# Four loaded ternary tiles, softplus column steps on GpSimd, and new instruction orders in a two-layer kernel

### What does this kernel compute?

```python
# 1: gated linear recurrence
gate_x, gate_a = sigmoid(block_diag(x, ig_w) + ig_b), sigmoid(block_diag(x, ag_w) + ag_b)
log_a = -8.0 * gate_a * softplus(a_param)
a, mult = exp(log_a), sqrt(1 - exp(2 * log_a))      # mult is 1 at the first token
h_t = a_t * h_(t-1) + (x * gate_x * mult)_t          # over 256 tokens
# 2: FFN with weights looked up in a table of 16 values
w = lut[idx]                                        # gate, up: 688 x 256, down: 256 x 688
y = (silu(x @ gate.T) * (x @ up.T)) @ down.T
# 3: attention over the 256 features of a sequence
scores = einsum('bes,bfs->bef', q.T, k.T) / sqrt(8); y = (softmax(scores) @ v.T).T @ Wo
# 4: FFN with ternary weights, scaled by the mean of |w| over groups of 64, RMS norm before the projection
y = rms_norm(silu(x @ g.T) * (x @ u.T)) @ p.T        # 1024 hidden
```

### Which lines change?

The ternary load ring has four buffers (the working tiles stay at two), the gate bias and nine of ten softplus instructions on VectorE move to GpSimd (as eleven there), and the lists of all engines but SyncE are put in a new order. The moved lines of the longer lists are shown where they matter most.

```diff
-        q_b = [sb(f"q_b{i}", [P, QC], BF16) for i in range(2)]
+        QB = 4
+        q_b = [sb(f"q_b{i}", [P, QC], BF16) for i in range(QB)]
...
 # GpSimd
             def load_ternary(q):
-                i = q % 2
-                if q < 2:
-                    pool.wait_ge(idx_in[IR - 1], 16)
+                if q < QB:
+                    pool.wait_ge(idx_in[IR - 1 if q < 2 else NL - 1], 16)
                 else:
-                    pool.wait_ge(q_add, q - 1)
+                    pool.wait_ge(q_add, q - QB + 1)
...
+            def gate_bias():
+                pool.wait_ge(gate_in, 16)
+                g.tensor_scalar(bias_h[:], bias_g, 0.5, None, ALU.mult).then_inc(bh, 1)
+
+            def softplus_first():
+
+                pool.wait_ge(sp_a, 3)
+                g.tensor_scalar(sp[:, 3, :], sp[:, 2, :], 1.0, None, ALU.add).then_inc(sp_d, 1)
+                pool.wait_ge(sp_d, 1)
+                g.tensor_scalar(sp[:, 5, :], sp[:, 3, :], 1.0, 1e-30, ALU.subtract, ALU.max).then_inc(sp_d, 1)
+                g.tensor_scalar(sp[:, 7, :], sp[:, 3, :], 1.0, None, ALU.is_equal).then_inc(sp_e, 1)
+                g.tensor_scalar(sp[:, 0, :], decay_p, 0.0, None, ALU.max).then_inc(sp_e, 1)
+                pool.wait_ge(sp_e, 1)
+                g.tensor_tensor(sp[:, 7, :], sp[:, 7, :], sp[:, 2, :], ALU.mult).then_inc(sp_e, 1)
+                g.tensor_tensor(sp[:, 4, :], sp[:, 4, :], sp[:, 2, :], ALU.mult).then_inc(sp_e, 1)
+
+            def softplus_last():
+                pool.wait_ge(sp_d, 3)
+                pool.wait_ge(sp_e, 4)
+                g.tensor_tensor(sp[:, 6, :], sp[:, 6, :], sp[:, 4, :], ALU.mult).then_inc(sp_d, 1)
+                pool.wait_ge(sp_d, 4)
+                g.tensor_tensor(sp[:, 6, :], sp[:, 6, :], sp[:, 7, :], ALU.add).then_inc(sp_d, 1)
+                pool.wait_ge(sp_d, 5)
+                g.tensor_tensor(sp[:, 6, :], sp[:, 6, :], sp[:, 0, :], ALU.add).then_inc(sp_d, 1)
+
+                pool.wait_ge(sp_d, 6)
+                g.tensor_scalar(decay_2[:], sp[:, 6, :], -8.0, None, ALU.mult).then_inc(sp_d, 1)
+                g.tensor_scalar(decay_1[:], sp[:, 6, :], -4.0, None, ALU.mult).then_inc(sp_d, 1)
...
             identity()
+            gate_bias()
             head_mask()
             gate_blocks()
+            softplus_first()
+            softplus_last()
             ln_pow(1, 0)
...
 # VectorE
-            def softplus(n):
...
+            def softplus_reciprocal():
+                dve.wait_ge(sp_d, 2)
+                v.reciprocal(sp[:, 6, :], sp[:, 5, :]).then_inc(sp_d, 1)
...
             ln_var(1, 0)
+            softplus_reciprocal()
             masks(1, 0)
             masks(1, 1)
-            ln_norm_even(1, 0)
-            softplus(3)
             masks(1, 2)
             lookup_low(0)
-            softplus(4)
+            ln_norm_even(1, 0)
...
 # TensorE
             lookup(1, 0)
             lookup(1, 1)
+            lookup(1, 2)
             ln_turn(1, 0)
             ln_turn(1, 1)
-            lookup(1, 2)
+            lookup(1, 3)
+            lookup(2, 0)
             gate(0, 0)
             gate(1, 0)
...
             values(1)
-            scores(1)
             ln_turn(4, 0)
             ln_turn(4, 1)
+            scores(1)
             t_up(0, 0)
             t_up(1, 0)
             weighted(1)
             t_up(2, 0)
+            t_up(3, 0)
             attended(1)
-            t_up(3, 0)
             t_up(4, 0)
+            t_up(5, 0)
             t_down(0, 0)
-            t_up(5, 0)
-            t_up(6, 0)
             t_down(1, 0)
-            t_up(7, 0)
-            ln_turn(4, 2)
-            ln_turn(4, 3)
             t_down(2, 0)
             t_down(3, 0)
             t_down(4, 0)
             t_down(5, 0)
+            ln_turn(4, 2)
+            ln_turn(4, 3)
+            t_up(6, 0)
+            t_up(7, 0)
             t_up(0, 1)
```

More of the change, by code:

```diff
@@ L203, in per_seq @@
             return [sem(f"{name}_{b}") for b in range(SQ)]
-        x_in, q_in = per_seq("x_in"), [sem(f"q_in{i}") for i in range(2)]
+        x_in, q_in = per_seq("x_in"), [sem(f"q_in{i}") for i in range(QN)]
         idx_in = [sem(f"idx_in{i}") for i in range(NL)]
@@ L497, in ternary_abs @@
                 i = q % 2
[L498 to L499 removed]
+                act.wait_ge(q_in[q], 16)
+                if q >= 2:
+                    act.wait_ge(q_add, q - 1)
+                s.activation(q_a[i][:], q_b[q % QB][:], ACT.Abs).then_inc(q_abs, 1)
             def ternary_mean(q, j):
@@ L557, in _ @@
             ln_copy(1, 0)
+            lookup_high(1)
             gate_tanh(0, 0, 0)
+            gate_tanh(0, 1, 0)
             gate_tanh(1, 0, 0)
-            lookup_high(1)
+            ln_norm_odd(1, 1)
+            lookup_high(2)
+            decay(0, 0)
             gate_tanh(1, 1, 0)
@@ L563, in _ @@
             decay_square(1, 0)
-            gate_tanh(0, 1, 0)
-            lookup_high(2)
-            decay(0, 0)
+            ln_copy(1, 1)
             decay(1, 0)
+            lookup_high(3)
             multiplier(0)
-            lookup_high(3)
+            gate_tanh(0, 0, 1)
             ternary_abs(0)
-            ln_norm_odd(1, 1)
+            gate_tanh(0, 1, 1)
+            lookup_high(4)
+            gate_tanh(1, 0, 1)
+            gate_tanh(1, 1, 1)
+            decay(0, 1)
             ternary_mean(0, 0)
-            ln_copy(1, 1)
+            lookup_high(5)
+            ternary_abs(1)
             ternary_mean(0, 1)
[L575 to L581, removed]
+            decay(1, 1)
             decay_square(0, 1)
-            ln_copy(2, 0)
-            lookup_high(5)
             ternary_mean(1, 0)
             decay_square(1, 1)
-            decay(0, 1)
-            decay(1, 1)
+            ln_norm_odd(2, 0)
             ternary_mean(1, 1)
+            ln_copy(2, 0)
             lookup_down(0)
@@ L595, in _ @@
             f_silu(2, 0)
+            lookup_down(2)
             f_silu(3, 0)
+            f_silu(4, 0)
             ternary_out(0)
-            f_silu(4, 0)
             f_silu(5, 0)
-            lookup_down(2)
+            ternary_abs(2)
             ln_copy(2, 1)
             ternary_out(1)
-            ternary_abs(2)
+            ternary_mean(2, 0)
+            ternary_abs(3)
+            ternary_mean(2, 1)
             f_silu(0, 1)
-            ternary_mean(2, 0)
+            ternary_mean(3, 0)
             f_silu(1, 1)
+            ternary_mean(3, 1)
             ln_norm_odd(3, 0)
-            ternary_mean(2, 1)
-            ternary_abs(3)
             f_silu(2, 1)
             ln_copy(3, 0)
-            ternary_mean(3, 0)
+            ternary_out(2)
+            ternary_abs(4)
             f_silu(3, 1)
-            ternary_mean(3, 1)
-            ternary_out(2)
             qk_even(0)
+            ternary_mean(4, 0)
+            ternary_out(3)
+            ternary_mean(4, 1)
+            ternary_abs(5)
             f_silu(4, 1)
-            ternary_out(3)
             f_silu(5, 1)
@@ L637, in _ @@
             t_silu(0, 0)
-            ternary_out(5)
+            t_silu(1, 0)
+            t_high(0, 0)
             t_square(0, 0)
+            t_square(1, 0)
+            t_high(1, 0)
             pb_copy(1)
-            t_high(0, 0)
-            t_silu(1, 0)
             t_silu(2, 0)
-            t_high(1, 0)
-            t_square(1, 0)
+            t_silu(3, 0)
             t_high(2, 0)
             t_square(2, 0)
-            t_silu(3, 0)
+            t_high(3, 0)
+            t_square(3, 0)
             t_silu(4, 0)
-            t_square(3, 0)
-            t_high(3, 0)
+            t_silu(5, 0)
+            t_square(4, 0)
             t_high(4, 0)
-            t_square(4, 0)
-            t_silu(5, 0)
+            t_high(5, 0)
+            t_square(5, 0)
+            ln_copy(4, 1)
             t_silu(6, 0)
-            t_square(5, 0)
-            t_high(5, 0)
+            t_silu(7, 0)
+            t_high(6, 0)
             t_square(6, 0)
-            t_high(6, 0)
-            t_silu(7, 0)
-            ln_copy(4, 1)
+            t_silu(0, 1)
+            t_square(7, 0)
             t_high(7, 0)
-            t_square(7, 0)
-            t_silu(0, 1)
             t_silu(1, 1)
+            t_square(0, 1)
             t_high(0, 1)
-            t_square(0, 1)
             t_square(1, 1)
@@ L933, in _ @@
             ln_stats(1, 1)
-            softplus(0)
             ln_mean(1, 0)
+            masks(0, 2)
             ln_mean(1, 1)
-            softplus(1)
-            masks(0, 2)
             masks(0, 3)
-            softplus(2)
             ln_var(1, 0)
+            softplus_reciprocal()
             masks(1, 0)
             masks(1, 1)
-            ln_norm_even(1, 0)
-            softplus(3)
             masks(1, 2)
             lookup_low(0)
-            softplus(4)
+            ln_norm_even(1, 0)
@@ L949, in _ @@
+            masks(1, 3)
+            masks(2, 0)
             ln_stats(1, 2)
-            softplus(5)
-            masks(1, 3)
-            softplus(6)
```

(168 more changed lines are left out.)

131 lines of the change are left out of this document (43 added, 88 removed).

### What does the profiler show before the change?

One profiled execution on the slowest core, in us unless ns is written; L12 is line 12 of the kernel. 1 busy time (PEld: TensorE's weight loads), 2 busy tenths in 40 slices (PEclk: granted clock), 3 DMA queues, 4 the chain that ended last, 5 costly groups with the idle time before them and its releaser, 6 DMA issues.

```text
span 131.9 us, 3523 instructions; the slowest of 8 cores (129.2 to 131.9 us)
## 1 busy us (share of the span) xinstructions
PE 120.4 (91%) x990; PEld 87.3 (66%) x990; DVE 102.9 (78%) x256; ACT 75.3 (57%) x148; POOL 28.4 (22%) x55
## 2 busy tenths in 40 slices
PE   4996997989899999999999999899689998999990
PEld 1332453435348499679875877556488997999990
DVE  4479999999999999977698928589971799465662
ACT  0401389986999514275954295816375776467810
POOL 4803330301300003012002020102000268024560
PEclk9999999999999999999999999999977999999999
DMA  3798999925000000506002360000000000000013
GB/s 34 169 305 272 290 247 147 287 107 159 7 0 5 0 0 2 85 0 79 1 5 28 51 73 9 2 0 0 5 0 0 0 0 5 0 0 5 5 34 125
DMA packets 5298, 8.39 MB, mean 64 GB/s; under 512 B 544, under 2 KB 3616, under 8 KB 5280
## 3 DMA queue, kind: packets, MB, share of 16 engines
q1 hardware_dynamic: 3648, 6.59, 17.8%
q0 software_dynamic: 1632, 1.57, 9.1%
HBM read 9.21 MB, written 0.52 MB: 74 GB/s over the span
## 4 chain that ended last, share of the span: by engine, by line
PE 59%; DVE 15%; issue 12%; DMA 4%; ACT 3%; POOL 2%; DVEq 2%; SPq 0%; ACTq 0%; POOLq 0%
PE bank L1167 43%; PE bank L1206 10%; DMA idx<-gu_idx 4%; DVE mask L809 3%; PE bank L1185 3%; POOL ln_rs L368 2%; PE bank L1257 1%; PE bank L1331 1%; DVE fw_lo L814 1%; ACT L523 1%; PE bank L1224 1%; DVE xn L787 1%; DVE ln_mv L776 1%; DVE xn L795 1%; DVE g_tx L834 1%
## 5 line engine op out<-in xcount | busy, mean ns | idle before, releaser
L1206 PE MATMUL bank<-mask,table 128*32 128x512 bf16 (+1 forms) x432 | 24.9, 369 | 2.4 <-DVE mask L809 1.5
L809 DVE TENSOR_SCALAR mask<-idx,entry 128x2048 bf16<-128x2048 int16 (+1 forms) x36 | 24.3, 717 | 2.6 <-DMA idx<-gu_idx 2.6
L1206 PEld LDWEIGHTS bank<-mask,table 128*32 128x32 bf16 x432 | 10.2, 96 | 15.1 <-issue 8.5
L1167 PE MATMUL bank<-n_hi,tw 128*128 128x256 f32 x64 | 17.2, 304 | 1.9 <-DVE n_lo L800 1.9
L1167 PE MATMUL bank<-n_lo,tw 128*128 128x256 f32 x64 | 16.4, 290 | 0.0
L368 POOL TENSOR_TENSOR ln_rs<-ln_ve,minus_half 128x2 f32<-128x2 f32 x8 | 7.0, 874 | 35.5 <-DVE ln_ve L780 35.4
L1167 PEld LDWEIGHTS bank<-n_hi,tw 128*128 128x128 f32 x64 | 12.5, 196 | 2.8 <-issue 2.5
L379 POOL TENSOR_TENSOR t_acc<-t_acc,t_sq 128x256 f32<-128x256 f32 x12 | 9.3, 775 | 23.4 <-ACT t_sq L550 22.8
L1167 PE MATMUL bank<-n_hi,fw_hi 128*128 128x256 f32 x44 | 14.1, 320 | 0.0
L1167 PEld LDWEIGHTS bank<-n_lo,tw 128*128 128x128 f32 x64 | 12.7, 198 | 0.1
L1167 PE MATMUL bank<-n_hi,fw_lo 128*128 128x256 f32 x44 | 12.4, 282 | 0.0
(11 more groups left out here) (125 smaller groups left out, 262.1 us busy)
## 6 DMA issues: line engine op xcount, KB each, us to landing
idx<-gu_idx SPq DMA_DIRECT2D x4, 512.0 KB, 9.3
idx<-dn_idx SPq DMA_DIRECT2D x3, 512.0 KB, 4.3
q_b<-w_gu POOLq DMA_DIRECT2D x4, 256.0 KB, 6.6
idx<-gr_idx SPq DMA_DIRECT2D x2, 384.0 KB, 5.5
xr<-L_attn_x SPq DMA_DIRECT2D x2, 256.0 KB, 8.3
q_b<-w_pr POOLq DMA_DIRECT2D x2, 256.0 KB, 4.5
out<-xr SPq DMA_DIRECT2D x4, 128.0 KB, 1.7
qkw<-L_attn_Wq SPq DMA_DIRECT2D x1, 256.0 KB, 4.7
```

Of the source, the lines that this page charges most:

```text
L809: v.tensor_scalar(mask[n % MR][:, :, 0:w], idx[l % IR][:, 0:4 * w].rearrange("p (j w) -> p j w", w=w), entry[:, e:e + 1], None, ALU.is_equ ...
L1167: ins = mm(place, l, r, start=first and ins is None, stop=last and i == len(terms) - 1, skip_group_check=True)
L1206: last = mm(lookup_bank(l)[j * QUAD:(j + 1) * QUAD, :], table[:, e, k, :], mask[n % MR][:, j, 0:w], start=(e, k) == (0, 0), stop=(e, k) == ...
```

### How long did it take before?

| | before |
|---|---|
| time, median of 3 runs | 133.74 us (132.56 to 133.88) |
| the profiled execution | 133.41 us |
| its span on the slowest core | 131.9 us |
| spans of the eight cores | 129.2 to 131.9 us |
| TensorE matmul busy | 120.4 us (91%) |
| VectorE busy | 102.9 us (78%) |
| ScalarE busy | 75.3 us (57%) |
| GpSimd busy | 28.4 us (22%) |
| chain that ended last | TensorE 59%, VectorE 15%, issue 12%, DMA 4% |

### What was expected?

VectorE was taken to set the pace from 10 to 30 us, TensorE from about 30 to 128.7 us. 133.74 - 1.6 - 0.3 - 0.1 = 131.7 us, range 129.8 to 134.0 us.

### What happened to the run time?

Slower: a run takes 2.5% more time than it did.

The changed kernel took 136.75 us (median of 4 runs, 136.66 to 136.93) against 133.73 us: slower by 3.0 us, ratio 1.0247, 95% interval 1.0188 to 1.0306. Comparisons in this document leave disturbed runs out, so a ratio and a median need not match exactly.

A forecast was written before the change was run, and what follows sets the result against it.

The forecast's parts named there:

- the early stretch: Before 30 us: softplus and bias off VectorE free 0.7 to 1.6 us, GpSimd's later power costs about 1 us; net gain 0.3 us.
- the swap of transposes and scores: On TensorE near 94 us: normalization 4's transposes, inputs ready, run before sequence 1's scores inside a 1.85 us wait; gain 1.6 us.
- the rest: Deeper load ring and earlier ternary work move VectorE and ScalarE work off the crowded middle, where TensorE hardly waited; gain 0.1 us.
- The way to the other side, 135.2 us: GpSimd's column chain delays the first normalization over 2 us, lookups starve, later covering does not repay; slower by over 1%: chance 0.13.

### Why was the prediction wrong?

The forecast was 131.7 us, faster by 2.0 us; measured were 136.75 us, slower by 3.0 us. **The main cause of the outcome is the new orders of the lists, in two parts: the lists up to 55 us, with softplus on GpSimd inside them, cost about 1.8 us, the lists behind them about 1.5 us.** With the early lists and the softplus put back as before and the rest left as changed, the kernel took 135.42 us, ratio 1.0113 to the kernel before, where the whole change has 1.0247. These ratios carry intervals of half a per cent either way, so each part is known to about 0.7 us. The traces agree. On cores with full clock the work behind the 55 us point took 74.7 to 74.8 us before and 76.2 to 76.3 us after, so 1.5 us are late (1.9 us with the old early lists in front). The spans of such cores put about 0.9 us on the early part, and the slowest cores can pay more for it, as TensorE lost its clock behind the early holes on five of eight cores in the profile after and on none with the early lists put back. Both parts are real, and which is the larger stays open. Within the early part, softplus and bias on GpSimd cost 1.3 us by the medians (135.44 us with them alone back on VectorE) and 0.65 us on cores with full clock.

In the terms of the forecast, on core 7 of both traces: the early stretch was to win 0.3 us and lost 2.2 us, the swap of transposes and scores was to win 1.6 us and won 0.3 us net, and the rest was to win 0.1 us and lost 0.6 us between 55 and 80 us and 1.1 us behind the weighted product of sequence 1 (near 97 us).

The steps of the prediction, one by one:

- *Transposes of normalization 4 moved ahead of the scores fill a wait of 1.85 us and gain 1.6 us.* This step failed in its mechanism. The wait did shrink, to 0.47 us, but two things were missed. First, "TensorE did not wait for the transposes, so their inputs are there" does not follow: they were there because 1.9 us of scores stood ahead; they were ready 0.2 us before they were used. Second, the scores start a long chain (maximum, exponentials, reciprocal, normalized weights), and 4.3 us lay between their end and the weighted product (with the swap alone; 3.5 us in the changed lists), filled by two products of about 1 us each and idle time. The 1.85 us of waiting hid that chain. Put alone into the kernel before, this swap made it slower, 136.33 us, with 1.24 us of new waiting before the transposes and 2.15 us before the weighted product. In the changed kernel the inputs of the transposes were ready in time (no wait before them at 93.56 us), and the stretch up to the first product behind them was 1.3 us shorter and the one from there to the weighted product 1.0 us longer.
- *Softplus on GpSimd: the power slips by 2 us, VectorE stands 1 us, and the net is a gain of 0.3 us.* The mechanism and its sizes were about right: on the slowest core the power started 1.7 us later and VectorE stood 1.05 us. The net had the wrong sign. In the rows that the forecast read, a column step pushed VectorE's next step back by 0.07 us, and against that VectorE stood 1.05 us in front of a power that the five column steps held back, and up to 1.53 us more at the second sequence; with the steps back on VectorE both stands were gone, and the kernel took 135.44 instead of 136.75 us. The Trainium skill, GPSIMD Engine Reference, Section 3.1 Elementwise — side-by-side cycle accounting, says that an instruction on GpSimd passes two software dispatch hops where VectorE has one; the trace agrees in direction only, with 0.65 and 0.66 us from one chained column step to the next (10.94, 11.59, 12.25 us), as these steps also ran beside VectorE's masks.
- *Deeper ring and earlier ternary work only relieve the middle, 0.1 us, and no other move of the early lists has a price.* This failed, and it holds the largest miss. VectorE's new list has 23 mask comparisons instead of 19 ahead of the first recurrence, which starts at 29.8 us instead of 26.7 us (medians of eight cores); with softplus alone back on VectorE it starts at 29.2 us, with the old early lists at 27.3 us. The transposes of the recurrence come 3.5 us later on TensorE, and three ternary sums stand side by side behind them, where TensorE waited 2.4 us for ScalarE's means. Filling that gap with two lookups made the kernel 4.2 us slower, since their masks came at 35.9 us. Moving the second power ahead of the ternary loads took VectorE's second stand away and gained nothing clear. With that move and softplus back on VectorE together, TensorE waited 1.4 us for ScalarE's odd normalization on the cores with full clock, instead of 0.3 us. The Trainium skill, PSUM — Partial Sum Buffer, Section Engine vs sequencer instructions, says that the queues of ScalarE, VectorE and GpSimd are strict FIFO; the trace agrees: VectorE stood 1.05 us with later masks waiting behind. What the four buffers do alone was not tried.
- *The way to the other side, 135.2 us:* it named the held-back first normalization, and that was real; it named neither the late recurrence nor the later half.

That the masks ahead of the recurrence cost the rest of the early part is argued from the traces: putting back all the early lists brought the recurrence forward to 27.3 us and the time down, and no run moved the masks alone. Open too is which moves make the 0.6 us between 55 and 80 us and the 1.1 us of small waits at the end.

### What carries over to other kernels?

A wait on the busiest engine is not free time: before filling it, look what chain runs in its shade, and when the inputs of the step you want to pull ahead are ready, not whether it waits where it stands now. In strict lists a small step moved to a slack engine is priced by what stands behind it there: eleven column steps, five of them right ahead of a power that others waited for, outweighed ten small instructions taken off VectorE. The same count belongs to every move: with four more masks ahead of it in the list, the first recurrence started some 2 us later even with softplus back on VectorE. Where a reordering is large, cut both kernels at points of equal work and compare the stretches between them on cores with equal clock: behind the 55 us point they agreed within 0.1 us from core to core here, while whole spans differed by 1.5 us. Putting one half back then tests it in a single run. And before a wait is removed from a trace of one core, look whether the other cores have it: 1.53 us on the slowest core were 0 to 1.0 us on the others.

### What did the runs show of the hardware?

The clock of TensorE fell behind waits of 0.9 to 2.2 us, and not on all cores. Granted clock (third column from the end) by microsecond in the kernel after, core 4, behind two waits of that core for ScalarE's means, 1.24 us that ended at 34.68 us and 1.44 us that ended at 36.49 us:

```profile
36.00:37.00 1.00, 0.38 (x1) 0.10 (x1) 0.89 (x3) 1.00 (x3) 0.65 (x1) 0.97 0.00 0
37.00:38.00 1.00, 0.82 (x9) 0.37 (x13) 0.79 (x3) 1.00 (x3) 0.83 (x2) 0.50 0.00 0
38.00:39.00 1.00, 1.00 (x16) 0.52 (x12) 1.00 (x3) 0.90 (x2) 0.78 (x2) 0.50 0.00 0
39.00:40.00 1.00, 1.00 (x13) 0.16 (x5) 1.00 (x2) 0.00 (x0) 0.76 (x2) 0.50 0.00 0
41.00:42.00 1.00, 1.00 (x24) 0.46 (x20) 0.63 (x1) 0.91 (x2) 0.00 (x0) 1.00 1.10 145
```

A clock of 0.50 is the 1.2 GHz level, 1.00 the 2.4 GHz level. In the profiled executions it fell so on five of eight cores after the change, from 34 to 40 us, on two before (there behind the 1.85 us wait at 94 to 96 us), and on six with the swap of transposes and scores alone, behind the 2.15 us wait that it opened. Over all the executions compared, 20 of 32 cores had lost it after the change, 50 of 120 before, and 19 of 32 with the swap alone. The time is that of the slowest core, and this was one that had lost the clock in all 15 executions before and all 4 after. In the profile before, the two cores that lost it had spans of 131.6 and 131.9 us, while the six others lay between 129.2 and 130.7 us; their stretch behind the 55 us point took 76.1 and 76.2 us instead of 74.7 to 74.8 us, so one loss there cost 1.4 us. The Trainium skill, TensorE: Matmul & The Clock Gate, Section What's actually happening, says that the throttled state is the default and activity releases it; the trace agrees, with the drop just behind the holes and the return to 1.00 at 41 us, after TensorE had been busy.

In the trace after, core 4, GpSimd's small column steps took 0.18 to 0.23 us while VectorE ran no mask comparison and 0.50 to 0.79 us while it did (0.79 us at 7.08 us, beside masks from 7.07 us; 0.21 us at 8.54 us, beside statistics). GpSimd's power -0.5 over 128x2 took 0.72 us while VectorE stood (13.53 us), and 1.21 us beside masks before the change (11.81 us). The Trainium skill, GPSIMD Engine Reference, Section 8. Key points, says that GpSimd shares its SBUF interfaces with VectorE and contends with VectorE's instructions in a 2-port perf mode or with two SBUF inputs; these rows agree with a shared path, though no run took the masks away, and none shows in which mode they run.
